# Cross-attention with FFN: reordering the front, one fp32 weight product, transposed keys

**Profile.** How to read it: one execution, slowest core, us unless ns; L and a number is a source line. 1 busy time by engine, 2 the same in 40 slices (tenths; PEclk the granted TensorE clock), 3 DMA queues, 4 the chain that set the end, 5 groups by cost and what they waited for, 6 DMA issues and landing times.

```text
span 180.2 us, 2094 instructions; the slowest of 8 cores (175.5 to 180.2 us)
## 1 busy us (share of the span) xinstructions
PE 157.4 (87%) x744; PEld 104.4 (58%) x744; DVE 118.2 (66%) x218; ACT 78.1 (43%) x115; POOL 89.3 (50%) x66
## 2 busy tenths in 40 slices
PE   0789988889999499959999999999999949999970
PEld 0556665678888388837854353444353417888760
DVE  0535999985131048846898656856996963399993
ACT  2121489245912102202278875754878631023321
POOL 1010779920999600023965997698496300000562
PEclk9999999999999969987999999999999996999998
DMA  5999998934226999946024000000000010000014
GB/s 134 130 221 305 354 282 181 325 99 104 48 73 146 257 243 226 218 83 217 0 71 169 0 2 0 4 0 4 4 2 0 4 62 7 9 0 0 0 58 175
DMA packets 8595, 18.99 MB, mean 105 GB/s; under 512 B 1586, under 2 KB 2498, under 8 KB 7938
## 3 DMA queue, kind: packets, MB, share of 16 engines
q1 hardware_dynamic: 7490, 15.37, 32.5%
q0 software_dynamic: 1088, 3.41, 7.5%
HBM read 11.24 MB, written 1.05 MB: 68 GB/s over the span
## 4 chain that ended last, share of the span: by engine, by line
PE 51%; DMA 15%; DVE 13%; SPq 9%; issue 5%; ACT 4%; POOL 2%; DVEq 0%
PE ps L386 10%; PE ps L548 9%; PE ps L415 9%; PE ps L405 8%; DMA ctx_sb<-in_ctx,rows_i 7%; DMA w_raw<-in_w 5%; PE ps L423 5%; SPq L273 4%; DMA ks<-kst_lo 3%; PE ps L516 3%; DVE m_run L965 3%; SPq L300 3%; PE ps L369 2%; ACT w_hi L657 2%; PE ps L370 2%
## 5 line engine op out<-in xcount | busy, mean ns | idle before, releaser
L965 DVE TENSOR_REDUCE m_run<-ps 128x1 f32<-128x512 f32 x64 | 44.0, 691 | 25.2 <-PE ps L386 24.6
L843 POOL TENSOR_TENSOR sums<-prob 128x2048 f32<-128x2048 f32 x7 | 32.1, 4588 | 10.5 <-ACT prob L685 10.5
L685 ACT ACTIVATE prob<-ps 128x1024 f32<-128x1024 f32 x32 | 31.3, 1023 | 13.1 <-PE ps L405 12.8
L386 PE MATMUL ps<-ks,qs 97*128 97x512 f32 x64 | 28.0, 440 | 4.7 <-DMA ks<-kst_lo 2.3
L386 PEld LDWEIGHTS ps<-ks,qs 97*128 97x128 f32 x64 | 12.6, 197 | 19.0 <-DVE m_run L965 10.8
L405 PE MATMUL ps<-qs,ks 99*128 99x512 f32 x64 | 20.5, 407 | 0.0
L415 PE MATMUL ps<-prob,vals 128*32 128x512 f32 x128 | 17.0, 604 | 0.0
L826 POOL TENSOR_TENSOR wf_lo<-wf_raw,wf_hi 128x512 fp32r<-128x512 f32 x4 | 5.1, 1286 | 22.0 <-ACT wf_hi L657 22.0
L887 POOL TENSOR_TENSOR shift<-shift,fb_b 128x512 f32<-128x512 f32 x2 | 2.5, 1280 | 25.3 <-ACT shift L801 25.3
L405 PEld LDWEIGHTS ps<-qs,ks 99*128 99x128 f32 x64 | 11.5, 190 | 6.1 <-ACT prob L685 2.5
L850 POOL TENSOR_TENSOR w_lo<-w_raw,w_hi 128x512 fp32r<-128x512 f32 x3 | 4.3, 1425 | 16.6 <-ACT w_hi L657 16.6
(11 more groups left out here) (143 smaller groups left out, 360.0 us busy)
## 6 DMA issues: line engine op xcount, KB each, us to landing
w_raw<-in_w SPq DMA_DIRECT2D x8, 256.0 KB, 8.6
qs<-qst_hi POOLq DMA_DIRECT2D x8, 192.0 KB, 6.3
ks<-kst_hi SPq DMA_DIRECT2D x8, 192.0 KB, 7.5
x_sb<-in_x SPq DMA_DIRECT2D x1, 1024.0 KB, 11.2
wq_raw<-in_wq SPq DMA_DIRECT2D x1, 1024.0 KB, 10.5
wk_raw<-in_wk SPq DMA_DIRECT2D x1, 1024.0 KB, 12.8
wv_raw<-in_wv SPq DMA_DIRECT2D x1, 1024.0 KB, 17.1
w_raw<-in_w SPq DMA_DIRECT2D x1, 1024.0 KB, 23.1
```

Of the source, the lines that this page charges most:

```text
L386: M.matmul(ps[:, 4 + turn % 2, :], qs[0:MASK_ROW + 1, h, qt * P:(qt + 1) * P], ks[0:MASK_ROW + 1, h, :], start=True, stop=True).then_inc(n ...
L685: A.activation(prob[:, u % 4, 2 * half:2 * half + 2, :], ps[:, 2 * half:2 * half + 2, :], ACT.Exp, scale=SCALE).then_inc(exp_done, 1)
L843: G.tensor_tensor(sums[:, pair % 2, :, :], prob[:, u % 4, :, :], prob[:, u % 4 + 1, :, :], ALU.add).then_inc(sum_done, 1)
L965: V.tensor_reduce(dst, ps[:, 4 + turn % 2, :], AX, ALU.max).then_inc(nat_done, 1)
```

**Timings so far.**

| What | us |
|---|---|
| median of 3 timed runs (179.66 to 190.33) | 180.16 |
| the profiled execution, its own time | 181.81 |
| its span on the slowest core | 180.2 |
| PE busy | 157.4 (87%) |
| DVE busy | 118.2 (66%) |
| ACT busy | 78.1 (43%) |
| POOL busy | 89.3 (50%) |
| mean granted clock of TensorE, share of full speed, slowest core | 0.968 |

**Reference program.**

```python
scores = jnp.einsum('bhqd,bhkd->bhqk', q, k) * scale
scores = jnp.where(mask == 0, -jnp.inf, scores)
attn = jax.nn.softmax(scores, axis=-1)
...
h = jnp.einsum('btc,cd->btd', x, weight)
h = jnp.einsum('btc,cd->btd', h, aux_weight1)
h = jnp.einsum('btc,cd->btd', h, aux_weight2)
return jnp.tanh(h + bias)
...
x = x + _L0_xattn_ref(_layernorm(x, axis=-1), ctx_1024, ctx_1024, mask_Bx1x1xS2_ik0, ...)
x = x + _L0_ffn_ref(_layernorm(x, axis=-1), ...)
```

**Change tried.**

- The mask and the routing constants come in one transfer, first. x comes next, in four transfers on two queues, ahead of the FFN weights. The query weights come in four pieces.
- w12 is one plain fp32 product for each 128 x 128 x 512 block (16 instructions of the program in place of 48), with no high or low parts of w1 and w2. The 8 blocks of the first half of the contraction run ahead of the transposes of x, the other 8 behind the key products; from the fourth of these on, a nat product follows each.
- The context is laid out on the host so that a gathered tile arrives transposed; its 16 transposes on TensorE are gone, and its high part is made from the gathered data itself.
- The query products use the PSUM banks 4 to 7. The 27 passes alone ahead of the first nat product are gone.
- The low parts of the query, key, value and w3 weights are made by VectorE and not by GpSimd. ScalarE rounds the value and w3 weights between the keys and not ahead of them.
- Sixteen dummy products of ones are put around the routing products at the start, in a bank that nothing reads before it is written again.

```diff
-        ALONE = 27
+        SECOND = 2 * KC
+        SECOND_ALONE = 3
         BEHIND = 2
...
+            for n in range(SECOND):
+                todo.append(("w12", n, 0))
+                if n >= SECOND_ALONE:
+                    todo.append(between.pop(0))
...
+            sp.dma_start(route[:, :], route_in).then_inc(route_ld, 16)
+            for t in range(2):
+                sp.dma_start(x_sb[:, t, :], x[t * P:(t + 1) * P, :]).then_inc(x_in[t], 16)
+            for kc in range(2):
+                sp.dma_start(w12_first[:, kc, :, :], w12[:, kc, :, :]).then_inc(w12_in[kc], 16)
             for kc in range(KC):
-                if kc == 2:
-                    sp.dma_start(x_sb[:, :, :], x.rearrange("(t p) d -> p t d", p=P)).then_inc(x_in, 16)
-                sp.dma_start(w1_raw[:, kc, :], w1[:, kc, :]).then_inc(w12_in[kc], 16)
-                sp.dma_start(w2_raw[:, kc, :], w2[:, kc, :]).then_inc(w12_in[kc], 16)
-                if kc == 0:
-                    sp.dma_start(mask_sb[:, :], mask).then_inc(mask_in, 16)
-                    sp.dma_start(const[:, :], const_in).then_inc(const_ld, 16)
-            sp.dma_start(ident[:, :], ident_in).then_inc(ident_ld, 16)
-            sp.dma_start(wq_raw[:, :, :], wq).then_inc(wq_in, 16)
-            sp.dma_start(bqkv_c[:, :], bqkv).then_inc(bqkv_in, 16)
+                sp.dma_start(wq_raw[:, kc, :], wq[:, kc, :]).then_inc(wq_in[kc], 16)
             sp.dma_start(wk_raw[:, :, :], wk).then_inc(wk_in, 16)
+            sp.wait_ge(xT_ps, QT)
+            for kc in range(2, KC):
+                sp.dma_start(w12_second[:, kc - 2, :, :], w12[:, kc, :, :]).then_inc(w12_in[kc], 16)
             sp.dma_start(wv_raw[:, :, :], wv).then_inc(wv_in, 16)
+            sp.dma_start(w3_raw[:, :, :], w3).then_inc(w3_in, 16)
             sp.dma_start(bo_b[:, :], bo.partition_broadcast(P)).then_inc(bo_in, 16)
-            sp.dma_start(w3_raw[:, :, :], w3).then_inc(w3_in, 16)
 
             sp.wait_ge(ones_set, 3)
-            sp.wait_ge(p12_ps, KC)
+            sp.dma_start(qs[MASK_ROW:MASK_ROW + 1, :, :].bitcast(F32).rearrange("p h (a n) -> p (h a) n", n=P),
+                         ones[0:1, :].bitcast(F32).unsqueeze(1).to_broadcast([1, H * QT, P])).then_inc(qs_rows, 16)
+            sp.wait_ge(w12_half, 1)
             sp.dma_start(ks[MAX_ROW:MAX_ROW + 2, :, :].bitcast(F32).rearrange("p h (a n) -> p (h a) n", n=P),
                          less_rows[:, :].unsqueeze(1).to_broadcast([2, H * GT, P])).then_inc(ks_rows, 16)
             sp.wait_ge(rows_ready, 2)
             mask_in_rows(0)
...
+            def w12_product(kc, m):
+
+                pe.wait_ge(w12_in[kc], 16)
+                raw = w12_first[:, kc, :, :] if kc < 2 else w12_second[:, kc - 2, :, :]
+                ins = M.matmul(ps[:, m, :], raw[:, 1, m * P:(m + 1) * P], raw[:, 0, :], start=kc == 0, stop=kc == KC - 1)
+                if kc == KC - 1:
                     ins.then_inc(p12_ps, 1)
-
...
-            w12_high(0, range(KC))
-            w12_low(0, range(2))
-
-            pe.wait_ge(const_ld, 16)
+                elif kc == 1 and m == KC - 1:
+                    ins.then_inc(w12_half, 1)
+
+            def transpose_x(t):
+                pe.wait_ge(xn_ready, t + 1)
+                transposes(4 + t, lambda c: xn[:, t, c * P:(c + 1) * P]).then_inc(xT_ps, 1)
+
+            def warm(bank, n):
+
+                for _ in range(n):
+                    M.matmul(ps[:, bank, :], ones[:, :], ones[:, :].unsqueeze(1).to_broadcast([P, 4, P]), start=True, stop=True)
+
+            pe.wait_ge(ones_set, 2)
+            warm(7, 8)
+            pe.wait_ge(route_ld, 16)
             pe.wait_ge(act_ready, 1)
-            M.matmul(ps[0:NT, 4, 0:1], const[0:NT, C_BEFORE:C_BEFORE + NT], act_t[:, 0:1], start=True, stop=True)
-            M.matmul(ps[0:P, 5, 0:1], const[0:NT, C_ONES:C_ONES + P], act_t[:, 0:1], start=True, stop=True).then_inc(pre_ps, 1)
-
-            w12_low(0, range(2, KC))
-            w12_high(1, range(KC))
-            w12_low(1, range(KC))
-            w12_high(2, range(KC))
+            M.matmul(ps[0:NT, 4, 0:1], const[:, C_BEFORE:C_BEFORE + NT], act_t[:, 0:1], start=True, stop=True)
+            M.matmul(ps[0:P, 5, 0:1], const[:, C_ONES:C_ONES + P], act_t[:, 0:1], start=True, stop=True).then_inc(pre_ps, 1)
+            warm(7, 8)
             pe.wait_ge(place_ready, 1)
-            M.matmul(ps[0:P, 6, 0:NT], const[0:NT, C_FIRST:C_FIRST + P], place[:, :], start=True, stop=True)
+            M.matmul(ps[0:P, 6, 0:NT], const[:, C_ROW:C_ROW + P], place[:, :], start=True, stop=True)
             M.matmul(ps[0:NT, 7, 0:P], place[:, :], mbias[:, :], start=True, stop=True).then_inc(route_ps, 1)
-            w12_low(2, range(KC))
-            w12_high(3, range(KC))
-
+            for kc in range(2):
+                for m in range(KC):
+                    w12_product(kc, m)
             pe.wait_ge(rows_ready, 2)
             pe.wait_ge(ident_ld, 16)
-            for half in range(2):
-                w12_low(KC - 1, range(2 * half, 2 * half + 2))
-                for t in range(2 * half, 2 * half + 2):
-                    pe.wait_ge(xn_ready, t + 1)
-                    transposes(4 + t, lambda c: xn[:, t, c * P:(c + 1) * P]).then_inc(xT_ps, 1)
-
+            for t in range(QT):
+                transpose_x(t)
+
+            def q_passes(m, left, right, first, last):
+                cols = slice(m * P, (m + 1) * P)
+                for kc in range(KC):
+                    if left is wq_hi and right is xT_hi and m == 0:
+                        pe.wait_ge(wq_h, kc + 1)
+                    if left is wq_lo and m == 0:
+                        pe.wait_ge(wq_l, kc + 1)
+                    ins = M.matmul(ps[:, 4 + m, :], left[:, kc, cols], right[:, kc, :], start=first and kc == 0, stop=last and kc == KC - 1)
+                if last:
+                    ins.then_inc(q_ps, 1)
 
             pe.wait_ge(xT_h, QT)
-            for m in range(HG):
-                cols = slice(m * P, (m + 1) * P)
-                pe.wait_ge(p12_l, m + 1)
-                for left, right in ((wq_hi, xT_hi), (wq_hi, xT_lo), (wq_lo, xT_hi)):
-                    if right is xT_lo and m == 0:
-                        pe.wait_ge(xT_l, QT)
-                    for kc in range(KC):
-                        if left is wq_lo and m == 0:
-                            pe.wait_ge(wq_l, kc + 1)
-                        ins = M.matmul(ps[:, m, :], left[:, kc, cols], right[:, kc, :], start=left is wq_hi and right is xT_hi and kc == 0,
-                                       stop=left is wq_lo and kc == KC - 1)
-                ins.then_inc(q_ps, 1)
-                if m >= 1:
-                    for j in ((0, 1), (2, 3), ())[m - 1]:
-                        pe.wait_ge(ctx_in[j], 16)
-                        transposes(4 + j, lambda c: ctx_sb[:, j, c * P:(c + 1) * P]).then_inc(ctxT_ps, 1)
+            for m in range(2):
+                pe.wait_ge(xT_l, m + 1)
+                q_passes(m, wq_hi, xT_hi, True, False)
+            pe.wait_ge(xT_l, QT)
+            for m in range(2):
+                q_passes(m, wq_hi, xT_lo, False, False)
+            for m in range(2):
+                q_passes(m, wq_lo, xT_hi, False, True)
+            for m in range(2, HG):
+                q_passes(m, wq_hi, xT_hi, True, False)
+                q_passes(m, wq_hi, xT_lo, False, False)
+                q_passes(m, wq_lo, xT_hi, False, True)
 
             pe.wait_ge(wk_l, KC)
             pe.wait_ge(ctxT_l, GT)
             for m in range(HG):
                 cols = slice(m * P, (m + 1) * P)
+                pe.wait_ge(q_l, m + 1)
                 product(4 + m, lambda kc: (wk_hi[:, kc, cols], wk_lo[:, kc, cols]),
...
                     if n % BANK_PASSES == 0:
-                        pe.wait_ge(q_l, bank + 1)
+                        pe.wait_ge(p12_l, bank + 1)
...
-                act.wait_ge(ctxT_ps, j + 1)
-                high(ctxT_hi[:, :, j * P:(j + 1) * P], ps[:, 4 + j, :].rearrange("p (a c) -> p a c", c=P), ctxT_h)
+                act.wait_ge(ctx_in[j], 16)
+                high(ctxT_hi[:, j, :, :].rearrange("p a c -> p (a c)"), ctxT_raw[:, j, :], ctxT_h)
...
-            for kc in range(KC):
-                act.wait_ge(w12_in[kc], 32)
-                high(w1_hi[:, kc, :], w1_raw[:, kc, :], w1_h)
-                if kc:
-                    high(w2_hi[:, kc, :], w2_raw[:, kc, :], w2_h)
-            act.wait_ge(wq_in, 16)
-            for kc in range(KC):
-                high(wq_hi[:, kc, :], wq_raw[:, kc, :], wq_h)
+            for t in range(2, QT):
+                act.dma_start(x_sb[:, t, :], x[t * P:(t + 1) * P, :]).then_inc(x_in[t], 16)
+            act.dma_start(ident[:, :], ident_in).then_inc(ident_ld, 16)
+            act.dma_start(bqkv_c[:, :], bqkv).then_inc(bqkv_in, 16)
+
...
-            high_p12(0)
-            high_p12(1)
-            for t in range(QT):
-                act.wait_ge(xT_ps, t + 1)
```

(134 more changed lines are left out.)

110 lines of the change are left out of this document (44 added, 66 removed).

**Estimate beforehand.** TensorE, fed by two late arrivals, was taken to set the end of the rewritten stretch. 180.2 - 12.6 + 6.9 + 1.1 = 175.6 us, or 173 with cheaper plain products or waits; forecast 174.8 us, range 170.5 to 179.5 us.

**Effect.** Run time went up by 2.9%.

The change made the kernel slower: 186.4 us median (183.95 to 196.09, 10 runs) against 180.41 us before (10 runs beside it), a ratio of 1.029 with a 95% interval of 1.023 to 1.035.

The account below looks back on a forecast made before the run.

Parts of the forecast that it names:

- x and the query products earlier: Kernel front: x lands by about 11 us instead of 15, query products at 19 us, key products at 31 us, 12.6 us earlier.
- The stacked keys follow the key products as before, 2 us quicker: Key products to landed stacks, 19.4 us before: first keys on ScalarE give another 2 us to the stacked keys.
- TensorE waits about 1 us longer: Ahead of the first maxima: three plain products (2.6 us) against 27 passes (6.2 us), so about 1 us more wait for stacked keys.
- The plain products cost at most 0.86 us each: FFN weight products on TensorE: four quarter-width ones take 0.86 us together, so a full one costs at most that.
- Eight plain products are paid back behind the keys: Eight plain products move behind the key products on TensorE, costing at most 6.9 us.
- The strongest way to the other side: Loads and gather share transfer queues: keys land no earlier than 35 us, key products start only 6 us earlier, 182 us.
- The starting point: The 180.2 us of the kernel before, from which the sum subtracts and adds its terms.

Follow-up runs that it names:

- second run of the kernel with the passes ahead: Kernel after the change with 8 plain products and 24 value passes ahead of the first nat product, repeated: 174.61, 177.65 and 179.13 us with no core's clock under 0.96.

**Why the prediction was wrong.**

The main cause: after the change TensorE stands still for 10.2 us (median; before 2.3 us) until the stacked keys have landed, and work that used to be in front of that point stands behind it. With all eight second-half plain products and 24 value passes put ahead of the first nat product again, and nothing else touched, the median span of the cores fell from 182.1 to 169.4 us (before the change: 177.7 us). In the three executions with a clock of 0.96 or more on all cores that kernel took 174.6 to 179.1 us, against medians of 180.7 us before the change, beside it, and 186.4 us after.

Two things made the wait. On the slowest core of each kernel it grew by 9.6 us, from 2.3 to 11.9 us. The way from the end of the query products to the first nat product took 6.7 us longer (26.2 against 19.5 us), and 2.8 us less work stood in front of the nat products (four plain products, 3.4 us, in place of 27 passes, 6.2 us). Each was also tried alone. With the 27 passes of the kernel before moved behind the wait, the wait grew from 2.3 to 8.9 us, and the scores started 3.7 us later, counted from the first key product. With the large query stacks of the kernel after held back, the wait fell from 10.2 to 2.4 us, and the first nat product came 8.7 us earlier.

Point by point:

- *x and the query products earlier.* Right in direction, 3 us too generous. The first query product was expected at 19 us and came at 22.4 us; the key products were expected 12.6 us earlier and began 9.7 us earlier (33.9 us against 43.6 us). The eight plain products ahead of the transposes, which were to run while x was loading, began only at 10.43 us, when their weights had landed, and took 8.83 us and not 6.9.
- *The stacked keys follow the key products as before, 2 us quicker.* This is the step that failed. It took the 19.4 us from the first key product to the landed stack as fixed and took 2 us off it; measured were 26.2 us (33.9 to 60.1 us). The 2 us from rounding keys ahead of weights were there: the first low keys were ready 4.4 us after the first key product, before the change 6.4 us. But GpSimd had lost its work on low parts, and issued its 2.36 MB of large query stacks at 35.7 us instead of 54.9 us, between the small query stacks and the first key stacks. About half of that comes from the earlier queries (the last low queries were ready at 35.4 us, before at 45.1 us); the other half is that GpSimd no longer had low parts to make then. The transfer engines were 0.33 busy from 36 to 54 us before and 1.04 after. With these large stacks held back until the first key stacks had landed, the first nat product came 16.9 us after the first key product (median), in place of 24.6 us and close to the 17.4 us that the prediction implied; it started at 51.2 us in place of 59.9 us.
- *TensorE waits about 1 us longer.* It waited 7.9 us longer (median), in the main by the same failed step. The working was also loose: the text counts three plain products ahead of the first maxima, and four stand there; 6.2 us of passes less 2.6 us of plain products less the 2 us of quicker keys make 1.6 us, with four products 0.8 us, and the sum has 1.1 us.
- *The plain products cost at most 0.86 us each.* Right at full clock: 0.86 us. At a clock of 0.50 they took 1.71 us, right behind the wait, and the eight at the start took 1.10 us each on average.
- *Eight plain products are paid back behind the keys.* Right in amount, wrong in place. Four of them (3.4 us) and 27 passes (6.2 us) landed behind the unfilled wait and not in it. The sum let all this cost only a wait 1.1 us longer, since the stacked keys were to come 2 us sooner behind the key products; they came 6.7 us later behind them.
- *The clock.* The sum had no term for it. Behind the long idle the granted clock was 0.50 for some 6.4 us; keeping TensorE busy with dummy products in the wait took 2.6 us off.
- *The strongest way to the other side.* It named 182 us, near the spans, but by a late gather. The gather was not late: the gathered keys were being rounded at 28.2 us. So that nearness is luck.
- *The starting point.* The sum starts from the span of the slowest core, 180.2 us, though the time of that execution was 181.81 us. That is 1.6 us on the side of the forecast.

The balance at the start of the scores (median): the first nat product is 3.1 us earlier, and the work behind it is 9.7 us more (27 x 0.232 + 4 x 0.86). Idle time and slow clock in that stretch are 1.8 us less than before (2.8 us against 4.6 us, what is left of 35.5 and 27.6 us when passes, plain and nat products are taken at full clock), since the second idle of before is gone. That is the 7.9 us by which the stretch is longer (9.7 - 1.8); less the 3.1 us it is 4.8 us, and the scores start 5.5 us later, since each figure is a median over cores of its own.

What stays open: why issuing on SyncE's queue slows down while GpSimd's large transfers are issued, and how much the shared queue (2.6 us less wait with the loads on ScalarE's queue) and the collision add when both are mended. The two weren't tried together, nor was holding the large stacks back together with putting the passes ahead.

**What to carry to other kernels.**

When a change frees an engine, look at what that engine issues next. Here an engine off the critical path issued 19 us sooner, and its large transfers went in front of small ones that TensorE was waiting for; what had kept them apart was no order in the program, but its workload and the later queries. When work is moved across a wait, price it by the side on which it lands, and keep enough work that needs nothing in front of any point where a chain of transfers ends: 9.0 us of ready work put into the wait was worth 12.7 us of span, with the clock and 1.5 us by which the stacked keys landed earlier included. A transfer that is held back must still land in time for its own reader: held back, the large stacks made TensorE wait 2.2 to 5.0 us later on.

**What the runs showed of the hardware.**

- Issuing a small stack of 64 KB took SyncE's queue 0.57 to 0.62 us, and up to 1.66 us while GpSimd's twelve stacks of 192 KB were issued and just behind them (38 to 46 us on core 5 after the change, transfer share 1.03). From 48 to 55 us it took 0.57 us again at a share of 1.04. With GpSimd's stacks held back, the twelve small query stacks took 7.4 to 7.6 us to issue on all eight cores, in place of 11.0 to 13.6 us. The traces don't show why.
- Issuing a stack early into full engines didn't make it land early. With the mask rows first, the key stacks' last transfer of core 6 took 12.78 us to land, against 5.19 us on core 5 after the change.
- The four mask rows of 8 KB each took 7.6 to 9.6 us to issue on the eight cores after the change, behind loads, and 3.6 to 4.4 us on the eight cores where they were issued ahead of the second half of the FFN weights, the value weights, w3 and bo. In the kernel before they took 3.0 to 8.9 us.
- Behind its wait of 11.9 us TensorE ran at 1.2 GHz (0.50 granted) for 6.4 us on core 5 after the change. In the second run of the kernel with the passes ahead, the first nat products took at most 0.48 us on seven cores, behind waits of 0 to 1.7 us, and up to 0.63 us on the eighth, behind 2.9 us. In the kernel before, nearly the same wait (2.2 to 2.4 us) left the first one at 0.47 us on five cores and at 0.77 us on two, and one of 3.6 us left it at 0.47 us, so the length of the wait alone doesn't decide it.
